# Second copies ahead of later banks, divisions around the means on VectorE, and banks of their own for duos turned without a job between

**Profiler page.** How to read it: one execution, slowest core, us unless ns; L and a number is a source line. 1 busy time by engine, 2 the same in 40 slices (tenths; PEclk the granted TensorE clock), 3 DMA queues, 4 the chain that set the end, 5 groups by cost and what they waited for, 6 DMA issues and landing times.

```text
span 998.9 us, 28586 instructions; the slowest of 8 cores (992.5 to 998.9 us)
## 1 busy us (share of the span) xinstructions
PE 911.0 (91%) x10800; PEld 613.7 (61%) x10800; DVE 635.4 (64%) x2202; ACT 606.0 (61%) x1990; POOL 366.7 (37%) x268
## 2 busy tenths in 40 slices
PE   2889888999999999999989899999999899999987
PEld 1666556666665756666665655676666666666654
DVE  5566468566766586755866677755776656666563
ACT  3272476656657477556668658565676556566673
POOL 4140025366522224267522222465632222233341
PEclk9999989999999899999999999999999899999998
DMA  7131302130140311221222132201112030311220
GB/s 178 33 80 32 70 15 60 27 82 8 47 104 17 85 50 54 53 46 36 53 59 56 44 83 67 54 15 40 33 36 65 15 91 25 76 55 48 60 47 29
DMA packets 58863, 53.16 MB, mean 53 GB/s; under 512 B 10196, under 2 KB 55960, under 8 KB 58728
## 3 DMA queue, kind: packets, MB, share of 16 engines
q1 hardware_dynamic: 57380, 50.64, 21.0%
q10 hardware_dynamic: 1348, 0.71, 0.3%
HBM read 31.11 MB, written 20.28 MB: 51 GB/s over the span
## 4 chain that ended last, share of the span: by engine, by line
PE 74%; DVE 10%; ACT 7%; issue 5%; POOL 2%; DMA 1%; ACTq 0%; DVEq 0%; POOLq 0%
PE bank L1293 14%; PE bank L1120 11%; PE bank L1177 10%; PE bank L1282 9%; PE bank L1134 8%; PE bank L1259 7%; PE bank L1128 7%; PE bank L1235 3%; ACT probT L646 3%; ACT sq L672 2%; DVE probT L823 2%; ACT prob L637 2%; DVE kpad L896 1%; DVE msc L815 1%; PE bank L1204 1%
## 5 line engine op out<-in xcount | busy, mean ns | idle before, releaser
L601 POOL TENSOR_TENSOR prob<-prob,rden 128x784 f32<-128x784 f32 x109 | 163.7, 1502 | 386.8 <-DVE rden L1061 386.8
L637 ACT ACTIVATE prob<-msc,nmx 128x196 f32<-128x196 f32 x588 | 263.5, 450 | 22.4 <-DVE nmx L815 11.4
L646 ACT ACTIVATE probT<-bank 112x512 f32<-112x512 f32 x211 | 125.1, 593 | 209.6 <-PE bank L1293 209.5
L815 DVE CUSTOM_DVE_ANT_0 msc<-bank,bmask 128x196 f32<-128x196 f32 x588 | 176.8, 356 | 70.8 <-PE bank L1282 69.2
L1293 PE MATMUL bank<-id_s,prob 128*112 128x128 f32 x1176 | 188.1, 283 | 25.3 <-ACT probT L646 21.4
L1293 PEld LDWEIGHTS bank<-id_s,prob 128*112 128x112 f32 x1176 | 126.8, 135 | 82.0 <-issue 62.9
L569 POOL TENSOR_TENSOR nrm<-nrm,nhalf 112x16 f32<-112x16 f32 x46 | 133.9, 2924 | 66.6 <-DVE nrm L1000 66.6
L1120 PE MATMUL bank<-xband,qk_s 96*128 96x448 f32 x336 | 140.9, 543 | 0.0
L1282 PE MATMUL bank<-kpad,qwin 32*64 32x196 f32 x2352 | 133.8, 338 | 0.8 <-DVE kpad L891 0.8
L1177 PE MATMUL bank<-wq,xtok 97*112 97x288 f32 x448 | 122.4, 412 | 3.4 <-ACT vst L700 1.7
L1259 PE MATMUL bank<-probT,vring 112*32 112x64 f32 (+1 forms) x4704 | 106.5, 224 | 18.8 <-DVE probT L823 13.3
(11 more groups left out here) (139 smaller groups left out, 1029.2 us busy)
## 6 DMA issues: line engine op xcount, KB each, us to landing
vring<-value_map SPq DMA_DIRECT2D x256, 73.5 KB
value_map<-vst SPq DMA_DIRECT2D x56, 168.0 KB
out<-xbuf SPq DMA_DIRECT2D x56, 168.0 KB, 2.1
xbuf<-in_x SPq DMA_DIRECT2D x12, 672.0 KB, 6.0
xbuf<-in_x SPq DMA_DIRECT2D x4, 336.0 KB, 7.5
mask_scratch<-in_table SPq DMA_DIRECT2D x48, 1.5 KB
wq<-in_w1t ACTq DMA_DIRECT2D x2, 192.0 KB
mask_scratch<-bmask SPq DMA_DIRECT2D x1, 294.0 KB
```

Source lines behind the costliest of these rows:

```text
L601: nc.gpsimd.tensor_tensor(four, four, rden[:, k % 2, :, None].broadcast_to([128, 4, NK]), ALU.mult)\
L637: last = nc.scalar.activation(prob[:, n % PROBS, j, 0:NK], msc[:, n % SCORED, j, :], ACT.Exp, bias=nmx[:, n % SCORED, j:j + 1], scale=-1.0 ...
L646: nc.scalar.activation(probT[:, d % 2, 0:m], psT[0:KA, 0:m], ACT.Copy).then_inc(s_trs.sem, 1)
L815: last = nc.vector.tensor_tensor_reduce(out=msc[:, n % SCORED, j, :], in0=psS[j][:, NK * (n % 2):NK * (n % 2) + NK], in1=bmask[:, pair, :] ...
```

**Starting point.**

- median of 3 runs: 1000.28 us (999.34 to 1002.74)
- profiled execution: 1000.66 us; span of its slowest core 998.9 us, of its cores 992.5 to 998.9 us
- granted TensorE clock, mean of each core: 0.973 to 0.990
- TensorE (PE) busy: 911.0 us, 91%
- VectorE (DVE) busy: 635.4 us, 64%
- ScalarE (ACT) busy: 606.0 us, 61%
- GpSimd (POOL) busy: 366.7 us, 37%
- the chain that ended last: PE 74%, DVE 10%, ACT 7%, issue 5%, POOL 2%

**Task.**

```python
# x: (32, 192, 56, 56) f32; G=32 groups, 6 heads of 32, windows of 7x7, centres 2x2
def _L0_conv_ref(x, W1, b1, Wv, bv, W2, b2, alpha, beta):       # clustering layer
    val = conv1x1(x, Wv, bv)
    xq = conv1x1(x, W1, b1)
    xq = split_fold(xq)          # 8 heads x 4 folds of 28x28 pixels
    val = split_fold(val)
    centers = adaptive_pool(xq).reshape(b, c, PH * PW).transpose(0, 2, 1)
    center_values = adaptive_pool(val).reshape(b, c, PH * PW).transpose(0, 2, 1)
    ...
    sim = jax.nn.sigmoid(beta + alpha * jnp.einsum('bmc,bnc->bmn', cn, xn))
    idx = jnp.argmax(sim, axis=1)
    mask = jax.nn.one_hot(idx, PH * PW, axis=1, dtype=sim.dtype)
    sim = sim * mask
    agg = jnp.einsum('bmn,bnc->bmc', sim, vf) + center_values
    agg = agg / (mask.sum(axis=-1, keepdims=True) + 1.0)
    out = jnp.einsum('bmn,bmc->bnc', sim, agg)
    ...
    out = conv1x1(out, W2, b2)
    return out

def _L1_conv_ref(x, qkv_w, qkv_b, proj_w, proj_b, bias_table):  # 7x7 neighbourhood attention
    qkv = jnp.einsum('bcyx,oc->boyx', x, qkv_w) + qkv_b[None, :, None, None]
    ...
    attn = jnp.stack([jnp.einsum('bhdyx,bhdyx->bhyx', q, kp[:, :, :, i // win:i // win + H, i % win:i % win + W]) for i in range(win * win)], axis=2)
    attn = attn + bias_table.T[None, :, :, None, None]
    attn = jax.nn.softmax(attn, axis=2)
    ...
    out = jnp.einsum('bcyx,oc->boyx', out, proj_w) + proj_b[None, :, None, None]
    return out

x = x + _L0_conv_ref(_gn(x), ...)      # _gn: group norm over 32 groups of 6 channels
x = x + _L1_conv_ref(_gn(x), ...)
```

**Patch.** A duo turned in a step with no job between becomes a side job `turn` with a bank of its own out of `psX`. The signal of the copies is split in two, one for even and one for odd duos. VectorE copies the second turned duo behind the first side job only where that job is the step's first, in the pair-2 `qk` job between its two halves, and otherwise ahead of its banks. VectorE also divides in steps 7 to 9 and from 32 on of the first three images, and copies the second duo in step 22. ScalarE copies a second duo ahead of the exponent of the second duo.

```diff
--- before.py
+++ after.py
@@ -151,6 +151,8 @@
 def plan():
 
     jobs = {g: [] for g in range(-SS, SS * B + ATTEND + 3)}
+
+    alone = {g: [("turn",) + divmod(2 * (g - TURN) + 1, STEPS)] for g in range(TURN, SS * B + TURN)}
     cluster = [cluster_jobs(img) for img in range(B)]
     attention = [attention_jobs(img) for img in range(B)]
     for g in jobs:
@@ -162,6 +164,8 @@
         for n in range(max(len(own), len(middle))):
             mixed += middle[n:n + 1] + own[n:n + 1]
         jobs[g] = lead + mixed + end
+        if not jobs[g] or jobs[g][0][0] in ("mean", "sums"):
+            jobs[g] = alone.get(g, []) + jobs[g]
     return jobs
 
 
@@ -169,7 +173,7 @@
 END = max(JOBS) + 1
 BY = {"qk": ("act", "dve", "dve"), "v": "act", "proj": "dve", "shift": "dve", "mean": "dve", "centres": "dve",
       "spread": "dve", "pixels": "dve", "feat": "act", "tok": "dve", "sums": "dve", "simT": "dve", "sumsT": "dve",
-      "agg": "dve", "gout": "dve", "out0": "dve"}
+      "agg": "dve", "gout": "dve", "out0": "dve", "turn": "turned"}
 
 
 def emptier(job):
@@ -195,7 +199,11 @@
 
 
 
-    return "dve" if g < SS * (B - 1) and CHUNKS <= g % SS < MINIMA[1] else "pool"
+
+    k = g % SS
+    if g >= SS * (B - 1):
+        return "pool"
+    return "dve" if MEAN0 <= k <= CENTRE + 1 or CHUNKS <= k < MINIMA[1] or k >= MEAN1 else "pool"
 
 
 
@@ -204,7 +212,7 @@
 
 def copier(g):
 
-    return "act" if g < SS * (B - 1) and CHUNKS <= g % SS < MEAN1 else "dve"
+    return "act" if g < SS * (B - 1) and CHUNKS <= g % SS < MEAN1 and g % SS != COSINES[1] - 1 else "dve"
 
 
 def for_scalar(g):
@@ -358,9 +366,12 @@
         s_rden = Signal("row_sums_inverted", SS)
         s_norm = Signal("probabilities_divided", SS)
         s_tr = Signal("probabilities_turned", STEPS)
-        s_trs = Signal("turned_probabilities_copied", STEPS)
+        s_trs = [Signal(f"turned_probabilities_copied_{n}", SS) for n in range(2)]
         s_av = Signal("attention_ready", 2 * NBAND)
         s_on = Signal("attention_copied", 3 * NBAND)
+
+        def turned_bank(img, d):
+            return psX[INDEX["turn", img, d] % 3] if ("turn", img, d) in INDEX else psT
 
         def probabilities(k):
 
@@ -643,7 +654,7 @@
             def copy_turned(img, d):
                 m = 256 * len(DUOS[d])
                 act.wait_ge(s_tr.sem, s_tr.at(img, d + 1))
-                nc.scalar.activation(probT[:, d % 2, 0:m], psT[0:KA, 0:m], ACT.Copy).then_inc(s_trs.sem, 1)
+                nc.scalar.activation(probT[:, d % 2, 0:m], turned_bank(img, d)[0:KA, 0:m], ACT.Copy).then_inc(s_trs[d % 2].sem, 1)
 
             def copy_attention(img, d):
 
@@ -748,11 +759,11 @@
 
                 for job in mine[0:1]:
                     empty(job)
-                for img, d in now[1:2]:
-                    exponent(img, d, 0)
                 if copier(g) == "act":
                     for img, d in turned[1:2]:
                         copy_turned(img, d)
+                for img, d in now[1:2]:
+                    exponent(img, d, 0)
                 for job in mine[1:2]:
                     empty(job)
                 for img, d in now[1:2]:
@@ -820,7 +831,7 @@
             def copy_turned(img, d):
                 m = 256 * len(DUOS[d])
                 dve.wait_ge(s_tr.sem, s_tr.at(img, d + 1))
-                nc.vector.tensor_copy(probT[:, d % 2, 0:m], psT[0:KA, 0:m]).then_inc(s_trs.sem, 1)
+                nc.vector.tensor_copy(probT[:, d % 2, 0:m], turned_bank(img, d)[0:KA, 0:m]).then_inc(s_trs[d % 2].sem, 1)
 
             def shift(img, g):
                 dve.wait_ge(s_rstd.sem, s_rstd.at(img, g + 1))
@@ -875,7 +886,7 @@
                     dve.wait_ge(s_chain.sem, s_chain.at(img, done + 7))
                     nc.vector.tensor_tensor(sims, won, wide(norms), ALU.mult).then_inc(s_won.sem, 1)
 
-            def empty(job):
+            def empty(job, amid=lambda: None):
                 dve.wait_ge(s_job.sem, INDEX[job] + 1)
                 kind, img = job[0:2]
                 ps = psX[INDEX[job] % 3]
@@ -892,6 +903,8 @@
                     else:
 
                         for e in range(2):
+                            if e == 1:
+                                amid()
                             dst = rows(kpad[64 * e:64 * e + 64, 1, :], WP)[:, PAD + QB * b:PAD + QB * b + QB, PAD:PAD + W]
                             last = nc.vector.tensor_scalar(dst, rows(ps[64:128, 0:BAND]), KBIAS(1)[64:128], None, ALU.add)
                         last.then_inc(done, 1)
@@ -1074,14 +1087,26 @@
                         dve.wait_ge(s_job.sem, INDEX[job] + 1)
                         chunk(job[2] + 2)
                 own = [job for job in JOBS[g] if emptier(job) == "dve" and job not in urgent]
-                for job in own[0:1]:
+                second = duos(g - TURN)[1:2] if copier(g) == "dve" else ()
+
+                def copy_second():
+                    for img, d in second:
+                        copy_turned(img, d)
+
+
+                early = [job for job in own if job == JOBS[g][0]]
+                if early and early[0][0] == "qk" and early[0][3] == 2:
+                    empty(early[0], copy_second)
+                else:
+                    for job in early:
+                        empty(job)
+                    copy_second()
+                late = [job for job in own if job not in early]
+                for job in late[0:1]:
                     empty(job)
-                if copier(g) == "dve":
-                    for img, d in duos(g - TURN)[1:2]:
-                        copy_turned(img, d)
                 if lay:
                     amid_jobs(*lay)
-                for job in own[1:]:
+                for job in late[1:]:
                     empty(job)
                 if lay:
                     after_jobs(*lay)
@@ -1103,7 +1128,13 @@
                 for _ in range(n):
                     mm_t(psS[0][:, 0:128], id_s[:, :], id_s[:, :])
 
+            def copied(img, d):
+                pe.wait_ge(s_trs[d % 2].sem, s_trs[d % 2].at(img, d // 2 + 1))
+
             def emptied(job):
+                if job[0] == "turn":
+                    copied(job[1], job[2])
+                    return
                 pe.wait_ge(s_emp[emptier(job)].sem, EMPTIED[job])
                 if job[0] == "qk" and job[3] == 2:
                     pe.wait_ge(s_two.sem, s_two.at(job[1], job[2] + 1))
@@ -1113,6 +1144,10 @@
                 if INDEX[job] >= 3:
                     emptied(ORDERED[INDEX[job] - 3])
                 ps = psX[INDEX[job] % 3]
+                if kind == "turn":
+
+                    turn(img, job[2])
+                    return
                 if kind == "qk":
                     b, k = job[2:]
                     pe.wait_ge(s_xband.sem, s_xband.at(img, b + 1))
@@ -1239,7 +1274,7 @@
             def attend(img, step):
                 for d in (2 * step, 2 * step + 1):
                     units = DUOS[d]
-                    pe.wait_ge(s_trs.sem, s_trs.at(img, d + 1))
+                    copied(img, d)
                     four = units[0][2] < 2
                     b = units[0][0]
                     if d == FIRST[b]:
@@ -1284,15 +1319,20 @@
                 last.then_inc(s_scores.sem, 1)
 
             def turn(img, d):
-
                 pe.wait_ge(s_norm.sem, s_norm.at(img, d // 2 + 1))
-                if d or img:
-                    pe.wait_ge(s_trs.sem, s_trs.at(img, d))
+                alone = ("turn", img, d) in INDEX
+                if not alone and (d or img):
+
+                    before = divmod(STEPS * img + d - 1, STEPS)
+                    copied(*(before if ("turn",) + before not in INDEX else divmod(STEPS * img + d - 2, STEPS)))
+                ps = turned_bank(img, d)
                 for j in range(len(DUOS[d])):
                     for k in range(2):
-                        last = mm_t(psT[0:KA, 256 * j + 128 * k:256 * j + 128 * k + 128],
-                                    prob[:, (STEPS * img + d) % PROBS, j, KA * k:KA * k + KA], id_s[:, :])
-                last.then_inc(s_tr.sem, 1)
+                        one = mm_t(ps[0:KA, 256 * j + 128 * k:256 * j + 128 * k + 128],
+                                   prob[:, (STEPS * img + d) % PROBS, j, KA * k:KA * k + KA], id_s[:, :])
+                        if k == 0 and alone and j == len(DUOS[d]) - 1:
+                            one.then_inc(s_job.sem, 1)
+                one.then_inc(s_tr.sem, 1)
 
             pe.wait_ge(s_first.sem, 16 * len(FIRSTS))
             pe.wait_ge(s_init.sem, INITS)
@@ -1306,11 +1346,12 @@
                 for img, d in turned[0:1]:
                     turn(img, d)
 
-                between = [job for job in JOBS[g][0:1] if job[0] not in ("mean", "sums")]
+                between = JOBS[g][0:1]
                 for job in between:
                     fill(job)
                 for img, d in turned[1:2]:
-                    turn(img, d)
+                    if ("turn", img, d) not in INDEX:
```

(1 more changed line is left out.)

**After the run.** Run time went down by 3.0%.

The changed kernel takes 971.2 us (968.19 to 974.2) against 1000.56 us: ratio 0.970, interval 0.967 to 0.974. It is 29.4 us faster; the prediction had 11 us and a range that ended at 982 us.

A forecast was written before the change was run, and what follows sets the result against it. TensorE, busy 91% of the span, was taken to bound the steady part. Gains of 9 (banks), 5 (copies) and 2 (divisions) less 5 lost made 11 us, from 1000.3 to 989; predicted 989.5 us, range 982 to 998.

The forecast's parts named there:

- That TensorE's own waits alone count: Steady part: TensorE, busy 91% of the span and on 74% of the chain of waits, bounds it; only its waits count.
- Banks of their own: Sixteen steps with no job between their two turns: waits of 12.4 us go, part returns in the next step, 9 us counted.
- Price of a wait: Turns in the last stretch: nine waits cost 7.0 us, 0.78 us each; sixteen make 12.4 us.
- Earlier copies: Attention matmuls waiting 13.3 us behind VectorE: copying the second duo ahead of later banks takes away 5 us.
- Divisions on VectorE: Turn's three waits for GpSimd's division: 2 of 3.3 us won; 24 more VectorE divisions delay banks and maxima, 5 us lost.
- The strongest case against: 24 divisions hold back maxima and shift chains around the means by 23 us, copies gain 12 us: 1011 us; slower, chance 0.07.

**Why the forecast fell short: the direction held, two gains were counted too small and a cost that did not come was counted.**

The kernel became 29.4 us faster, 1000.56 to 971.2 us. The main cause is two kinds of short wait of TensorE for turned probabilities that are gone: the banks of their own alone made it 14.1 us faster, the earlier copies alone 11.9 us, the moved divisions alone 1.8 us, together 27.8 us. The forecast was 11 us: 9 from the banks, 5 from the copies, 2 from the divisions, less 5 for work that VectorE would do later.

**That TensorE's own waits alone count** held as far as it was looked into. TensorE is busy 91% of the span, and each step whose change was followed in the traces changed at a wait of TensorE or at its clock. What the prediction left out is the clock.

**Banks of their own, forecast 9 us, measured 14.1 us.** The forecast took sixteen waits of 0.78 us, each of a turn for the bank that the copy ahead of it empties, less a part that comes back as another wait. The count of sixteen turns was right, and a part did come back. Step 29 of the last image grew from 3.46 to 4.05 us with the banks alone, since TensorE now reaches a load of value strips before it has landed, and step 26 of the first three images became only 0.30 us shorter. Outside the stretches where the clock fell, the steps sum to about 10 us (step 32 of three images 2.9, step 26 of them 0.9, steps 26 to 35 of the last image 4.5 net of what came back, the two turns behind the last scores 1.7); steps 3 and 4 of the first image together became 0.4 us longer, since the clock fell over step 4. This leaves 9.6 us, close to the 9 us. So the term missed mainly by the clock: by the mean over the cores it gave 1.7 us at the end and 1.0 us in the steps 33. Some 0.7 us more stand ahead of the first scores, where three cores had been at half rate for longer before, and the slowest core gained 1 us more than the mean; how much of this is chance is not shown. Before the change the granted clock was half of full, the 1.2 GHz level, over most of the last projection:

```profile
972.80:976.70 3.90, 3.90 (x57) 2.52 (x56) 2.26 (x10) 2.47 (x9) 1.50 (x1) 1.00 0.15 44
976.70:985.00 8.30, 4.67 (x104) 3.01 (x102) 2.19 (x5) 2.88 (x7) 1.49 (x1) 1.00 0.08 23
985.00:993.10 8.10, 4.94 (x8) 2.06 (x8) 1.36 (x2) 0.00 (x0) 0.00 (x0) 0.73 0.15 42
```

and in the changed kernel it stayed at 2.4 GHz:

```profile
948.10:952.00 3.90, 3.90 (x57) 2.51 (x56) 2.26 (x10) 2.58 (x11) 1.89 (x2) 1.00 0.17 48
952.00:958.60 6.60, 4.23 (x104) 3.09 (x103) 2.16 (x5) 2.89 (x7) 1.49 (x1) 1.00 0.09 26
958.60:964.90 6.30, 3.23 (x8) 1.39 (x8) 1.36 (x2) 0.00 (x0) 0.00 (x0) 1.00 0.19 55
```

With the earlier copies alone, where the two waits are still there, it stayed up as well on this core:

```profile
963.60:971.90 8.30, 4.66 (x104) 3.01 (x102) 2.19 (x5) 2.88 (x7) 1.49 (x1) 1.00 0.08 23
971.90:978.30 6.40, 3.25 (x8) 1.44 (x8) 1.36 (x2) 0.00 (x0) 0.00 (x0) 1.00 0.18 54
```

These are consecutive windows from the last scores to the end on core 2: stretch and length, then busy time and count of PE, PEld, DVE, ACT and POOL, then the granted clock and what the DMA did. In the window ahead of the projection TensorE was busy 4.67 of 8.30 us before, 4.23 of 6.60 us after. The projection's eight matmuls then took 4.94 us and 3.23 us. With the copies alone the window ahead was as long and as busy as before (8.30 and 4.66 us), and the projection took 3.25 us. So the two waits cost 1.7 us by themselves, and the clock that fell behind them cost 1.7 us more. With a bank of its own given only to the two turns behind the last scores, this end went from 20.29 to 16.91 us, with the clock up on all eight cores, and the kernel took 996.31 instead of 1000.68 us. So without the two waits the clock stays up; with them it fell on all eight cores before the change, but on only six of eight with the copies alone. What else decides it was not found. By such a drop, step 33 of an image took before the change 7.29 us on cores where the clock stayed up and 8.96 to 10.3 us where it fell. The Trainium skill, on its page TensorE: Matmul & The Clock Gate, section A second HAM failure mode: psum-queue depth-cycling, tells of a kernel whose TensorE idled so often for very short times between groups of matmuls that its clock went back and forth between the half and the full rate. This trace agrees in part: before the change the clock fell near the end on each of the eight cores behind waits under 1 us, and after it on none over the projection, but the same waits did not bring the drop on two cores of the run with the copies alone.

**Price of a wait.** The forecast multiplied the 0.78 us that the profile shows for one wait of a turn. The steps shortened by 0.92 to 0.97 us where nothing came back. The profile shows the group of four matmuls ahead of the wait as 0.65 us long, while another group behind such four starts some 0.5 us after them. The Trainium skill says, on its page Perfetto Trace Analysis, section Tensor Engine Instruction (MATMUL, LD_WEIGHTS), that the end of a matmul is estimated and not measured; the 0.15 us agree with that.

**Earlier copies, forecast 5 us of a row of 13.3 us, measured 11.9 us.** This is the largest miss. The row is the wait of the matmuls with the values (L1259, later L1294) for VectorE's copy. I read only the matmul's row and took less than half of it without looking at which waits would go. The weight loads of the same line wait longer (the whole span before; after; total us, times, longest us):

```profile
PEld bank L1259 <- DVE probT L823: 21.8, 42, 1.9
...
PEld bank L1259 <- ACT probT L646: 7.8, 12, 1.2
```
```profile
PEld bank L1294 <- DVE probT L834: 11.1, 13, 1.5
...
PEld bank L1294 <- ACT probT L657: 3.5, 5, 0.8
```

The two rows fell by 15.0 us together. One step shows how the rows differ: in step 12 of the last image the matmul's wait is shown as 0.58 us and the weight load's as 0.74 us, and the step became 0.72 us shorter (4.73 to 4.01 us). The sum of the rows is no forecast either: with the copies alone the two weight-load rows fell from 29.6 to 9.3 us, while the turn's waits for ScalarE's copy grew from 21.4 to 26.4 us. The waits were there because VectorE's program put the copy behind a bank that TensorE filled late or that took 1.4 us to empty, though the turned duo was ready; with VectorE's copy alone moved ahead the kernel took 988.62 instead of 1000.68 us. By it step 6 became 0.4 us and step 9 0.6 us shorter in each of the first three images, and eleven steps of the last image 0.4 to 0.7 us each. The price on the other side, banks emptied one copy of 0.68 us later, showed in new waits but hardly in the time: with VectorE's copy alone moved, no step grew by more than 0.1 us in the median of the cores but the end, where the clock stood lower for longer on six of the eight cores and did not fall on the other two.

**Divisions on VectorE, forecast 2 us won and 5 us lost, measured 1.8 us won.** The loss is the part that failed. VectorE does 24 more divisions of 0.98 us, 23 us in all, and the steps that grew with the divisions alone are 8 and 10, by 0.5 us each when summed over the images. The rest fell into VectorE's idle time. Its busy time rose by only 12 us (slowest core of each), since some of its other operations became shorter (on core 2 those on the centres by 5.7 us in sum). The 2 us won came mostly from elsewhere than forecast. The three waits of TensorE for GpSimd's division, 1.10 us each in step 33 of the first three images, did go, but TensorE then waited 1.32 instead of 0.22 us for VectorE's copy, so that step 33 fell from 7.29 to 6.91 us only, where the clock stayed up. The larger part is step 9, by 2.0 us over three images. That the gain is near the forecast 2 us is luck. Before the change the operation on the centres took 2.29 us beside GpSimd's work (core 2):

```profile
167.82 2.06 POOL L560 TENSOR_SCALAR xtok<-xbuf,rstd,nmr 97x224 f32<-97x224 f32 x4
167.86 2.29 DVE L996 SCALAR_TENSOR_TENSOR cent<-rcn,cent 16x256 f32<-16x256 f32 x1 [0.52 <-POOL rcn L578]
```

and 0.41 us after, when GpSimd's first operation stood beside VectorE's division, so that its four took 2.99 us instead of 2.06 us:

```profile
163.78 1.21 DVE L1079 TENSOR_TENSOR prob<-prob,rden 128x784 f32<-128x784 f32 x1
164.18 2.99 POOL L571 TENSOR_SCALAR xtok<-xbuf,rstd,nmr 97x224 f32<-97x224 f32 x4
164.92 0.41 DVE L1009 SCALAR_TENSOR_TENSOR cent<-rcn,cent 16x256 f32<-16x256 f32 x1
```

Beside this stands the shorter step 9, from 6.53 to 5.86 us with the divisions alone, where the operation takes 0.41 us too. The Trainium skill, page SBUF — State Buffer, section Who interferes with whom, says that a VectorE operation with two inputs in SBUF contends with a GpSimd one that reads it, and that the one that starts first holds the port. The traces agree: the same 16x256 operation took 2.29 us where GpSimd's group had started 0.04 us before it, and 0.41 us where VectorE's division had started 0.40 us before that group. That the order of starts is what changed is read from the two traces; no run varied it alone.

**The strongest case against** had the 24 divisions hold back the maxima by 23 us. It fell: the divisions alone did not make the kernel slower.

What stays open: why the clock falls in step 33 on some cores and images and not on others. It fell there in 17 of 24 places before the change, in 16 of 24 with the banks alone and in 11 of 24 after the whole change. It is open too why the same waits ahead of the last projection brought a drop on some cores and not on others.

**What to carry to other kernels.**

Where TensorE is 91% busy, list its short waits by both of its rows, matmul and weight load, take neither sum for the gain, and look at one of each kind in the timeline: what did the releasing engine do while its data were ready? A copy that the bottleneck needs next belongs ahead of banks that it needs later, even when each copy saves only 0.4 to 0.7 us. Measure steps from start to start; and look at the granted clock behind a run of waits: here its drop doubled the price of the last two. Before a gain is put down to the clock, look at every core, since the same waits did not bring the drop on all of them.

**What the runs showed of the hardware.**

- Some waits of 0.4 to 0.8 us, a few steps from the end, were followed on core 2 by matmuls of 881 ns in the median; with the two waits at the turns gone the same matmuls took 539 ns on every core. With the copies alone the waits were there as before, and on two of the eight cores the matmuls took 539 ns all the same.
- A VectorE operation of 0.41 us took 2.29 us beside four GpSimd operations of 0.52 us that followed each other, as long as all four of them and not as one.
- A loaded strip became the limit once the steps were 2.4 us long: on one core 1.13 us of wait in step 29 of the last image, where the steps of 3.4 us had none.
- Short waits are shown too short: where a turn's wait of 0.78 us was taken away, the step became 0.92 to 0.97 us shorter.
